# Other places for the small pieces of a scan's steps, and products with zeros on TensorE

**Trace summary.** One profiled execution on the slowest core, in us unless ns is written; L12 is line 12 of the kernel. 1 busy time (PEld: TensorE's weight loads), 2 busy tenths in 40 slices (PEclk: granted clock), 3 DMA queues, 4 the chain that ended last, 5 costly groups with the idle time before them and its releaser, 6 DMA issues. The chain is left out here.

```text
span 1964.1 us, 24868 instructions
## 1 busy us (share of the span) xinstructions
PE 1829.4 (93%) x9746; PEld 1071.9 (55%) x9746; DVE 1460.5 (74%) x1367; ACT 1089.0 (55%) x1481; POOL 873.9 (44%) x422
## 2 busy tenths in 40 slices
PE   5898898898897599999999999999989999999999
PEld 3676677677676255555555545555544444444444
DVE  5887977887987599999999999999984434432332
ACT  6777786786794455666655555555662423221221
POOL 2688687578686155555555545555531000000000
PEclk8998998989898799999999999999999999999999
DMA  6105206215215711161226112511220121121101
GB/s 198 51 30 196 78 25 229 67 45 169 93 40 193 262 60 59 49 246 63 72 94 250 60 59 71 225 60 60 91 86 29 43 86 64 39 70 65 65 22 43
DMA packets 92214, 186.96 MB, mean 95 GB/s; under 512 B 11074, under 2 KB 27714, under 8 KB 88002
## 3 DMA queue, kind: packets, MB, share of 16 engines
q1 hardware_dynamic: 92098, 185.38, 27.3%
HBM read 153.37 MB, written 31.98 MB: 94 GB/s over the span
## 5 line engine op out<-in xcount | busy, mean ns | idle before, releaser
L947 PE MATMUL ps<-pool 128*128 128x512 f16 x3840 | 856.7, 381 | 28.5 <-DVE pool L1997 19.2
L947 PEld LDWEIGHTS ps<-pool 128*128 128x128 f16 x3840 | 376.3, 98 | 456.9 <-issue 25.5
L2381 POOL TENSOR_TENSOR sc<-sc,bc 128x1024 f32<-128x1024 f32 x128 | 302.7, 2365 | 403.6 <-DVE pool L2074 252.6
L1798 DVE TENSOR_TENSOR_SCAN sc<-sc,ps 128x1024 f32<-128x1024 f32 x128 | 291.3, 2281 | 70.4 <-PE ps L774 56.8
L2270 POOL TENSOR_TENSOR sc<-sc,bc 128x1024 f32<-128x1024 f32 x128 | 304.0, 2393 | 46.5 <-DVE sc L1798 29.7
L1992 DVE TENSOR_TENSOR_SCAN sc<-sc,ps 128x1024 f32<-128x1024 f32 x128 | 292.1, 2282 | 5.9 <-ACT sc L1476 1.7
L1476 ACT ACTIVATE sc<-pt,negA 128x511 f32<-128x511 f32 x256 | 164.0, 710 | 169.7 <-DVE sc L1992 156.4
L748 PE MATMUL ps<-bc,x_sb 128*128 128x128 f32 x1536 | 208.6, 293 | 16.0 <-DVE sc L1798 15.9
L748 PEld LDWEIGHTS ps<-bc,x_sb 128*128 128x128 f32 x1536 | 197.3, 207 | 44.0 <-issue 25.5
L1601 ACT ACTIVATE bc<-ps 128x512 f32<-128x512 f32 x64 | 38.1, 596 | 270.8 <-PE ps L947 270.8
L2144 DVE SCALAR_TENSOR_TENSOR pool<-ps,bc 128x512 f32<-128x512 f32 x64 | 44.2, 690 | 191.6 <-ACT bc L1601 191.6
(11 more groups left out here) (166 smaller groups left out, 2047.9 us busy)
## 6 DMA issues: line engine op xcount, KB each, us to landing
bc<-bc SPq DMA_DIRECT2D x32, 1024.0 KB, 9.5
pool<-in_w SPq DMA_DIRECT2D x32, 1024.0 KB, 5.5
bc<-bc SPq DMA_DIRECT2D x40, 512.0 KB, 7.9
pt<-prep SPq DMA_DIRECT2D x16, 512.0 KB, 6.3
pool<-in_W1T SPq DMA_DIRECT2D x8, 1024.0 KB, 7.3
bc<-in_W3T SPq DMA_DIRECT2D x8, 1024.0 KB, 9.4
pool<-w2h SPq DMA_DIRECT2D x16, 512.0 KB, 5.0
pool<-in_inw SPq DMA_DIRECT2D x8, 512.0 KB, 4.6
```

The costliest lines, as they stand in the source:

```text
L947: ins = mm(out, wt[a], tok[b], start=(first and m == 0), stop=(last_k and m == 2))
L1798: V.tensor_tensor_scan(flat(h0[:, m % NH]), flat(dA0[:, m % ND]), ps[:, o:o + 2 * L], 0.0, ALU.mult, ALU.add).then_inc(scan_done, 1)
L2381: ins = G.tensor_tensor(h, h, bc[:, 1, NS * c:NS * c + NS, :], ALU.mult)
```

**Starting point.**

- median of 3 runs: 1966.07 us (1960.15 to 1967.03)
- the profiled execution's own time: 1965.88 us
- its span: 1964.1 us
- TensorE (PE) busy: 1829.4 us, 93%
- VectorE (DVE) busy: 1460.5 us, 74%
- ScalarE (ACT) busy: 1089.0 us, 55%
- GpSimd (POOL) busy: 873.9 us, 44%
- mean granted TensorE clock: 0.957

**Reference program.**

```python
x  = einsum('ed,bld->bel', in_proj_w, ctx)            # in_proj
u  = silu(conv4(x) + conv_b)                          # taps
dt, B, C = split(einsum('ke,bel->bkl', x_proj_w, u))  # x_proj
delta = softplus(dt_proj_w @ dt + dt_bias)            # dt_proj
state = state * exp(delta*A) + (delta*u) * B          # scan over the tokens
y  = (einsum(state, C) + D*u) * silu(z)               # sum over the states, gate
x  = x + tanh(g) * y
x  = x + tanh(g) * experts(layernorm(x))              # 2 of 8 experts (layer 0)
...                                                   # layer 1, with a Hadamard transform
```

**Patch.** TensorE gets a `warm` function: products of a zero matrix with the identity, added to a PSUM bank. Eight stand in two steps of every batch, on the bank into which the states are being summed; 16 stand ahead of the first `turn_q`, 10 ahead of the tail's turns and 40 ahead of the experts. GpSimd clears the zero matrix at the start. The small pieces of all engines, and the order of the DMA issues, are permuted among the steps. The core of the diff (`+` and `-` inside `before` and `beside`; the ends of a step's lists are left out where only their order changes):

```diff
+    nought = sb("nought", [P, P])
...
+    WARM_PRO, WARM_TURN, WARM_LOAD = 16, 10, 40
...
+        def warm(bk, n, start=False):
+            for _ in range(n):
+                mm(bk[:, 0:P], nought[:, :], ident[:, :], start=start, stop=True, skip_group_check=True)
+
+        def warm_sum(b, s, n):
+            warm(bank[4 + (ET * b + s // NCH) % 2], n)
...
 # TensorE, before(b, s)
+            if s == 0:
+                dt_proj(2 * b, 2)
             if s == 1:
-                dt_proj(2 * b, 2)
+                dt_proj(2 * b, 3)
+            if s == 4:
+                in_proj(j1, 1)
+                warm_sum(b, s, 8)
+                in_proj(j1, 2)
+                d_times_u(ET * b + 1)
...
+            if s == 9:
+                turn_q(b, 3)
...
+            if s == 11:
+                d_times_u(ET * b + 2)
+            if s == 12:
+                x_proj(j1, 1)
+            if s == 13:
+                dt_proj(j1, 1)
-            if s == 16:
-                hadamard(8 * b + 3)
...
-            if s == 28:
-                if more:
-                    d_times_u(ET * b + 4)
-            if s == 29:
-                if more:
-                    turn_q(b + 1, 0)
             if s == 31:
-                if more:
-                    turn_q(b + 1, 1)
+                if b:
+                    logits(b - 1, 3)
 # TensorE, beside(b, s)
             if s == 3:
                 hadamard(8 * b + 0)
-                in_proj(j1, 1)
             if s == 4:
-                d_times_u(ET * b + 1)
-                in_proj(j1, 2)
                 in_proj(j1, 3)
...
             if s == 27:
                 if b:
+                    logits(b - 1, 1)
+                if more:
+                    d_times_u(ET * b + 4)
...
             if s == 29:
+                warm_sum(b, s, 8)
+                if more:
+                    turn_q(b + 1, 0)
                 if b:
                     logits(b - 1, 2)
...
             if s == 31:
+                if more:
+                    turn_q(b + 1, 1)
                 hadamard(8 * b + 7)
...
+        pe.wait_ge(dA_zero, 2)
+        warm(bank[4], WARM_PRO)
         turn_q(0, 0)
...
         pe.wait_ge(scan_done, STEPS)
+        warm(bank[0], WARM_TURN, True)
...
         end_phase(pe, 1)
+        warm(bank[0], WARM_LOAD, True)
...
 # VectorE, before(b, s)
+            if s == 4:
+                taps(j1, 0)
+            if s == 5:
+                taps(j1, 1)
+            if s == 11:
+                gate(ET * b)
-            if s == 6:
-                taps(j1, 3)
-            if s == 19:
-                gate(ET * b + 1)
...
 # VectorE, beside(b, s)
             if s == 3:
                 chain_a(2 * b, 1)
-                taps(j1, 0)
-                chain_b(2 * b, 1)
             if s == 4:
                 if b:
                     gate(ET * b - 1)
-                taps(j1, 1)
+                chain_b(2 * b, 1)
             if s == 5:
                 taps(j1, 2)
+                taps(j1, 3)
...
 # GpSimd
-            if s == 27:
-                if more:
-                    make_q0(ET * b + 4)
+            if s == 26:
+                if more:
+                    make_q0(ET * b + 4)
...
+        G.memset(nought[:, :], 0.0).then_inc(dA_zero, 1)
```

More of the change, by code:

```diff
@@ L434, in _ @@
             more = b + 1 < NB
+            next_had(8 * b)
             if more:
                 load_inw(j0)
-            next_had(8 * b)
             load_dtw(j1)
@@ L441, in _ @@
                 store_x(b - 1)
+            next_had(8 * b + 2)
+            if more:
+                load_ctx(b + 1)
+            store_d1(b, 0)
+            next_had(8 * b + 3)
             store_bc1(b)
             if more:
[L444 to L447, removed]
-            if more:
+                load_xpw(j0)
                 load_dtw(j0)
-                load_xpw(j0)
-                store_c(b + 1)
             next_had(8 * b + 4)
             if more:
+                store_c(b + 1)
+                load_b(b + 1, 2)
                 load_c(b + 1, 0)
             store_d1(b, 1)
-            next_had(8 * b + 5)
             if more:
@@ L459, in _ @@
                 load_c(b + 1, 1)
-            store_u1(b)
-            if more:
-                load_b(b + 1, 2)
-                load_b(b + 1, 5)
-            next_had(8 * b + 6)
+            next_had(8 * b + 5)
             if more:
@@ L469, in _ @@
             if more:
-                load_c(b + 1, 3)
+                load_b(b + 1, 5)
+            next_had(8 * b + 6)
             if b:
                 store_xT(b - 1)
+            store_u1(b)
             if more:
+                load_c(b + 1, 3)
                 load_c(b + 1, 4)
+                load_inw(j0 + 1)
                 load_c(b + 1, 5)
                 load_c(b + 1, 6)
-                load_inw(j0 + 1)
                 load_c(b + 1, 7)
@@ L793, in before @@
             if s == 18:
-                if b:
-                    turn_x(b - 1, 0)
-            if s == 19:
                 if more:
                     in_proj(j0, 3)
-            if s == 20:
-                dt_proj(j1, 3)
             if s == 22:
+                if b:
+                    logits(b - 1, 0)
+            if s == 23:
                 hadamard(8 * b + 4)
@@ L804, in before @@
                 if more:
-                    x_proj(j0, 0)
+                    turn_b(b + 1)
             if s == 25:
                 if more:
-                    turn_b(b + 1)
-            if s == 28:
-                if more:
-                    d_times_u(ET * b + 4)
-            if s == 29:
-                if more:
-                    turn_q(b + 1, 0)
+                    dt_proj(j0, 0)
+            if s == 26:
+                if b:
+                    turn_x(b - 1, 1)
             if s == 31:
-                if more:
-                    turn_q(b + 1, 1)
+                if b:
+                    logits(b - 1, 3)
         def beside(b, s):
@@ L822, in beside @@
             more = b + 1 < NB
-            if s == 1:
-                dt_proj(2 * b, 3)
             if s == 2:
@@ L838, in beside @@
             if s == 8:
+                turn_z(b, 2)
                 turn_q(b, 2)
-                turn_q(b, 3)
-            if s == 9:
-                turn_z(b, 2)
             if s == 10:
                 x_proj(j1, 0)
-                x_proj(j1, 1)
-            if s == 11:
                 hadamard(8 * b + 2)
@@ L849, in beside @@
                 dt_proj(j1, 0)
-            if s == 13:
-                dt_proj(j1, 1)
-                d_times_u(ET * b + 2)
             if s == 14:
@@ L858, in beside @@
                     in_proj(j0, 1)
-            if s == 19:
+                hadamard(8 * b + 3)
+            if s == 18:
+                if b:
+                    turn_x(b - 1, 0)
+            if s == 20:
                 d_times_u(ET * b + 3)
                 dt_proj(j1, 2)
[L862 to L865, removed]
+                dt_proj(j1, 3)
+            if s == 23:
                 if more:
+                    x_proj(j0, 0)
                     x_proj(j0, 1)
@@ L869, in beside @@
                 if more:
-                    dt_proj(j0, 0)
                     dt_proj(j0, 1)
             if s == 26:
-                if b:
-                    turn_x(b - 1, 1)
                 hadamard(8 * b + 5)
@@ L877, in beside @@
                 if b:
-                    turn_x(b - 1, 2)
+                    logits(b - 1, 1)
+                if more:
+                    d_times_u(ET * b + 4)
             if s == 28:
                 if b:
-                    logits(b - 1, 1)
+                    turn_x(b - 1, 2)
             if s == 29:
+                warm_sum(b, s, 8)
+                if more:
+                    turn_q(b + 1, 0)
                 if b:
@@ L888, in beside @@
             if s == 31:
+                if more:
+                    turn_q(b + 1, 1)
                 hadamard(8 * b + 7)
-                if b:
-                    logits(b - 1, 3)
         for et in range(ET):
@@ L1310, in before @@
                     hadamard_hi(8 * b - 1)
+            if s == 3:
+                hadamard_hi(8 * b + 0)
+                norm_z(b, 1)
+            if s == 4:
+                tap0(j1, 1)
+                tap0(j1, 2)
             if s == 7:
+                hadamard_hi(8 * b + 1)
+            if s == 8:
+                norm_z(b, 3)
                 silu_z(b, 1)
[L1313 to L1316, removed]
+                silu_z(b, 2)
             if s == 14:
@@ L1319, in before @@
                     tap0(j0, 0)
-            if s == 17:
-                round_one(j1, 0)
+            if s == 16:
+                hadamard_hi(8 * b + 3)
             if s == 19:
@@ L1324, in before @@
                     copy_x(b - 1, 0)
+            if s == 20:
+                if b:
+                    norm_x(b - 1, 1)
             if s == 21:
+                if more:
+                    silu_u(j0)
+            if s == 22:
+                soft_out(j1, 1)
```

(129 more changed lines are left out.)

**Forecast.** Layer 0 was taken as limited by TensorE mid-batch and VectorE around the turn. Gains of 3 us (prologue), half of 7 (turns) and 3 (tail, experts), order zero, summed to 9 to 10 us: 1957 us, range 1938 to 1977.

**Effect.** The kernel now needs 0.54% less time.

The changed kernel takes 1952.91 us (median of 13 runs, 1950.65 to 1957.62), the kernel before, on the same chip, 1965.44 us. The ratio is 0.9946, with a 95% interval of 0.9933 to 0.9960: faster by about 0.5%. The profiled execution took 1953.06 us with a span of 1951.0 us, and its mean granted TensorE clock is 0.974, before 0.957.

A forecast was written before the change was run, and what follows sets the result against it.

The forecast's parts named there:

- The permutation itself I count as zero: Layer 0's small pieces: their new order, which removes no work, was counted as 0 us, with a wide margin.
- 2.3 us in each of three turns, 7 us, of which I count half: Turns between batches: half-clock time comes back, 2.3 us each, 7 us in all, half counted because VectorE is nearly full.
- The prologue, 3 us forecast: Prologue, with VectorE nearly idle: 6.08 us at clock 0.51 would become 3.1 us, 3 us gained.
- The tail and the load, 3 us forecast: Tail and first expert products: 3 us gained, estimated from a 19.2 us wait and a start at half clock.
- After step 4 VectorE is full and nothing comes back: Each batch after step 4: no gain, since VectorE is full there.
- The way to the other side: Layer 0: zeros delay the sums VectorE's scan awaits, all 64 on the path, 17 us more, 1983 us; slower given 0.23.

**Why the prediction was right in the time and wrong in the cause.**

The forecast was 1957 us, 9 us less than before; 1952.91 us was measured, and the ratio of 0.9946 makes it a gain of about 11 us. The time lies in the range. The reasons do not hold, and that the number came out near is luck: the terms of the sum were all to come from the products with zeros, and the term for the order, which made the gain, was put at nothing.

**The main cause is the new order of the small pieces in steps 14 to 31 of a batch, not the products with zeros.** With the order alone and no zeros the ratio to the kernel before is 0.9940; with the zeros alone in the old order it is 1.0029; with only steps 14 to 31 in the new order 0.9929, and with only steps 0 to 13 new 0.9998 (the order of the other engines' pieces and, with steps 14 to 31, of the DMA issues went along). What the order brings is time at full clock. Over layer 0's whole scan, in one profiled execution of each, TensorE executes the same 3193 recorded products and is idle for the same 62 us with the new order alone as before, but it is busy 492.4 us in place of 510.4 at a mean clock of 0.95 in place of 0.91, and the scan takes 554.4 us in place of 572.3. In sum this is made in the three turns between batches (from the scan of step 20 to the first scan of the next batch), which shrink from 171.1 to 152.8 us; the rest evens out.

**"The permutation itself I count as zero" is the step that failed.** It was counted so because it removes no work. But it moves which products TensorE executes one behind another and where it waits, and the granted clock changed with that. The prediction looked for half clock only where TensorE waits long. In the kernel before the clock also fell where TensorE was hardly waiting: behind x_proj (48 output rows), the turn of B and dt_proj (16 rows), with a single wait of 0.77 us among them, the next eight full products took 3.78 us in place of 2.05. With those pieces alone moved, so that a step's eight full products lie between x_proj and the turn of B and a sum between the two of dt_proj, the half clock there was gone and the kernel 3.7 us faster (ratio 0.9981). With them alone put back in the new order the ratio went from 0.9940 to 0.9968.

Why the clock falls stays open. With the pieces put back, the clock stayed full behind them in two of three turns (2.05 us for the eight products, with a wait of 1.16 us ahead); over all profiles it fell in 9 of 12 turns with the old order of these pieces and in none of 18 with the new. So the order of this stretch bears on it and does not settle it. Which other pieces of steps 14 to 31, and on which engine, bring the rest was not separated; nor was it tried whether the small products, the short wait, or the sums (which are transposes) let the clock fall.

The Trainium skill ("TensorE: Matmul & The Clock Gate", section "Why this matters for your kernels") advises against idle gaps between bursts of products to keep the clock up. The trace of the kernel before agrees only in part: in the stretch just told the clock fell with a gap of 0.77 us as the only one.

**"2.3 us in each of three turns, 7 us, of which I count half", from the zeros, has no support.** The zeros of step 29 may shorten the turns in the profiles (149.6 and 147.2 us in two kernels with them, 153.0 and 152.8 in two without), but the whole kernel is no faster with all zeros (0.9946) than with none (0.9940).

**The prologue, 3 us forecast:** the seven microseconds that were at half clock are at full clock now, but the first scan starts only 0.8 us earlier (40.8 against 41.6 us). Over all profiles it starts at 40.7 to 41.1 us in the four kernels with these 16 zeros and at 41.3 to 44.7 in the six without, so what the zeros are worth there is not fixed more closely.

**The tail and the load, 3 us forecast:** without these 50 products the ratio is 0.9948, with them 0.9946, and the intervals (about 3 us to either side) would hide a gain or a loss of this size. In the changed kernel's profile the forty ahead of the experts, which began at half clock, delay the experts' first product by 4.9 us. So a gain is not shown.

**"After step 4 VectorE is full and nothing comes back"** is in line with the runs: the new order in steps 0 to 13 gives 0.9998.

**The way to the other side was real, at a third of its size.** The forecast named zeros that delay the sums, at 17 us for all 64; in the old order all 130 zeros cost some 6 us. It did not decide, because the order gained more. The price itself was near: it counted 273 ns for each, the record of a transpose, and ten products with zeros in a row took 2.40 us. In the new order, over layer 0's scan, TensorE is idle about 7.5 us less with the zeros than without and busy 10.3 us more.

**What to carry to other kernels.**

Reordering the same work was not neutral where TensorE was the limit: before counting a permutation as zero, mark where the granted clock falls in the old trace, and look at which products stood ahead of it, not only at the waits. To tell waits from clock, compare TensorE's idle time, its busy time and its number of products over a stretch that holds the same work in both kernels. Products with zeros are work too and have to be timed alone; a higher mean clock is no gain by itself (0.968 both in a kernel that lost 6 us and in one that gained 12). A rule for where to put the small pieces did not come out of these runs, since the same order kept the clock in some turns and lost it in others. And when a change has two parts, time each alone before crediting either: here the part that was argued for gave nothing.

**What the runs showed of the hardware that was not expected.**

The clock can stay low although TensorE is at work again. In the tail of the changed kernel the ten products with zeros end at 606.0 us, TensorE waits 4.5 us, and then come the turns and the router's products of eight columns; the windows over it:

```profile
602.00:609.00 7.00, 3.54 (x31) 3.13 (x28) 3.77 (x10) 0.86 (x2) 3.14 (x3) 0.99 1.01 329
609.00:616.00 7.00, 5.51 (x27) 5.51 (x27) 3.42 (x8) 5.84 (x10) 0.10 (x1) 0.50 1.01 353
616.00:623.00 7.00, 5.39 (x25) 5.20 (x25) 1.71 (x9) 0.82 (x1) 0.00 (x0) 0.50 0.77 311
```

TensorE is busy 5.51 and 5.39 of 7 us, at half clock throughout. The router's sixteen products took 6.84 us here, and 3.84 us in the kernel without the zeros of the tail. The ten zeros are not what did it: in two other kernels with the same zeros and the same wait of 4.5 us behind them the sixteen products took 3.73 and 3.81 us. What decides it is not shown.

Products that use a part of the array took as long as full ones at full clock: two in a row of 512 columns took 1.98 us with 16 rows (dt_proj) and 1.92 us with 48 output rows (x_proj), beside 1.98 us with all 128 by 128 (in_proj).
